# Earlier parts and picks for the next step, layer-2 weights in pieces, and all six full chunks in three passes, in a DLRM-style interaction kernel

## What was changed

Four things are moved or altered. The next step's three parts and its transposition are made after product 5 of the running step, on both ScalarE and VectorE, ahead of product 6; the next step's first pick and picks 0 and 1 are placed on TensorE ahead of layer 1's chunk 5, and pick 2 ahead of chunk 6. `copy_first` of the next step moves ahead of `copy_x1`. The weights of layer 2 are loaded in four pieces, each released by another step's `hi_ready`, with the dense layers' weights after them. Chunks 5 and 6 join the chunks in three passes, each with a high part on ScalarE and a low part on VectorE.

```diff
-SPLIT = (0, 1, 3, 4)
+SPLIT = (0, 1, 3, 4, 5, 6)
...
+        W1_LOADS, W1_FIELDS = 4, 10
+        WEIGHT_LOADS = 7
...
-            sp.wait_ge(hi_ready, 2)
-            sp.dma_start(w1_sb[:, :, :], w1.rearrange("(m n) o -> n m o", n=NO)).then_inc(weights_loaded, 16)
+            for i in range(W1_LOADS):
+                sp.wait_ge(hi_ready, i + 1)
+                m = slice(i * W1_FIELDS, min((i + 1) * W1_FIELDS, NF))
+                sp.dma_start(w1_sb[:, m, :], w1.rearrange("(m n) o -> n m o", n=NO)[:, m, :]).then_inc(w1_loaded, 16)
+            sp.wait_ge(hi_ready, W1_LOADS + 1)
             sp.dma_start(weights[:, WT1_AT:WT2_AT]...
+            sp.wait_ge(hi_ready, W1_LOADS + 2)
             sp.dma_start(weights[:, WT2_AT:WTD_AT]...
...
+            pick_first(0)
+            pick(0, 0)
+            pick(0, 1)
+            pick(0, 2)
+            pe.wait_ge(ws_ready, 4)
             for s in range(STEPS):
-                pick_first(s)
-                pick(s, 0)
-                pick(s, 1)
-                pick(s, 2)
-                if s == 0:
-                    pe.wait_ge(ws_ready, 4)
                 fill(s, 0)
...
                 layer1(s, 4)
                 fill(s, 6)
+                if s + 1 < STEPS:
+                    wait_made(s, 5)
+                    pick_first(s + 1)
+                    pick(s + 1, 0)
+                    pick(s + 1, 1)
                 layer1(s, 5)
+                if s + 1 < STEPS:
+                    wait_made(s, 6)
+                    pick(s + 1, 2)
                 layer1(s, 6)
...
+            copy_first(0)
             for s in range(STEPS):
-                copy_first(s)
                 round_high(s, 0)
...
                 round_high(s, 5)
-                end_fill(s, 5)
-                round_high(s, 6)
                 if s + 1 < STEPS:
                     part_high(s + 1)
                     part_mid(s + 1)
+                end_fill(s, 5)
+                round_high(s, 6)
                 end_fill(s, 6)
+                if s + 1 < STEPS:
+                    copy_first(s + 1)
                 copy_x1(s)
...
                     multiply_fields(s, c)
                     if c:
                         take_low(s, c - 1)
+                    if c == 5 and s + 1 < STEPS:
+                        prepare(s + 1)
                 take_low(s, CHUNKS - 1)
-                if s + 1 < STEPS:
-                    prepare(s + 1)
                 spread_x(s)
```

More of the change, by code:

```diff
@@ L200, in build @@
         consts_loaded = sem("consts_loaded")
+        w1_loaded = sem("w1_loaded")
         weights_loaded = sem("weights_loaded")
@@ L233, in build @@
         CONSTS = 3
-        WEIGHT_LOADS = 8
+        W1_LOADS, W1_FIELDS = 4, 10
+        WEIGHT_LOADS = 7
         def split_count(n):
@@ L368, in layer2 @@
                     if g == 0:
-                        pe.wait_ge(weights_loaded, 16 * WEIGHT_LOADS)
+                        pe.wait_ge(w1_loaded, 16 * W1_LOADS)
                     pe.wait_ge(prod_ready, 2 * GROUP * (g + 1))
@@ L384, in top_layers @@
                 if i == 0:
+                    pe.wait_ge(weights_loaded, 16 * WEIGHT_LOADS)
                     pe.wait_ge(outs_ready, TOPS[u][0][-1] + 1)
```

## What the kernel has to compute

```python
e = stack([tbl_f[ids[:, f]] for f in range(39)], axis=1)      # (1024, 39, 16)
X0 = Xi = e
for W in (W0, W1):                                            # (39*39, 128), (39*128, 128)
    z = einsum('bmd,bnd->bdmn', X0, Xi)
    z = z.reshape(B, D, 39 * Xi.shape[1])
    Xi = einsum('bdp,po->bod', z, W)
    res.append(Xi)
z = sum(concatenate(res, axis=1), axis=-1)                    # (1024, 256)
h = concatenate([z, dense_ctx], axis=1)
h = maximum(h @ W_top1 + b_top1, 0)
h = maximum(h @ W_top2 + b_top2, 0)
y = h @ W_top3                                                # (1024, 1)
```

## Where the time went without the edit

| what | value |
| --- | --- |
| time, median of 3 runs (lowest, highest) | 480.76 us (479.38, 481.17) |
| profiled execution: its own time, its span | 478.89 us, 477.1 us |
| TensorE (matmuls) busy | 424.6 us, 89% |
| VectorE busy | 321.5 us, 67% |
| ScalarE busy | 233.7 us, 49% |
| GpSimd busy | 308.3 us, 65% |
| gathers (320): first of step 2, last one | 30.03 us, 407.57 us |
| start of the cast of the gathered rows, steps 2 and 31 | 47.88 us, 435.59 us |
| TensorE, one step: three-pass chunk 4 starts, float32 chunks 5 and 6 start | 279.68 us, 280.48 us |
| VectorE, first product of a step, steps 20 and 29 | 283.75 us, 414.22 us |
| VectorE, seventh product of a step and the low part before it start | 279.45 us, 278.84 us |
| granted TensorE clock, mean | 0.979 |

### One profiled run, no edit

How to read it: one execution, slowest core, us unless ns; L and a number is a source line. 1 busy time by engine, 2 the same in 40 slices (tenths; PEclk the granted TensorE clock), 3 DMA queues, 4 the chain that set the end, 5 groups by cost and what they waited for, 6 DMA issues and landing times. The chain is left out here.

```text
span 477.1 us, 6870 instructions
## 1 busy us (share of the span) xinstructions
PE 424.6 (89%) x2406; PEld 278.6 (58%) x2436; DVE 321.5 (67%) x522; ACT 233.7 (49%) x437; POOL 308.3 (65%) x324
## 2 busy tenths in 40 slices
PE   4386788999897999999899999999899999999997
PEld 1053444666465656666466655666566666666696
DVE  2375888887876774687787774577787775477500
ACT  1133555556553554555655554455565555455422
POOL 5777777777777777777777777777777777100000
PEclk9769799999999999999999999999999999999999
DMA  5029101000000100000010000000000100000000
GB/s 144 6 58 266 9 7 8 6 8 7 8 7 7 8 6 7 8 9 7 6 8 8 7 8 6 8 6 9 6 9 7 8 7 8 2 1 1 1 1 0
DMA packets 13852, 8.40 MB, mean 18 GB/s; under 512 B 6517, under 2 KB 11898, under 8 KB 13818
## 3 DMA queue, kind: packets, MB, share of 16 engines
q0 software_dynamic: 10240, 2.58, 7.1%
q1 hardware_dynamic: 3578, 5.39, 4.0%
HBM read 7.94 MB, written 0.00 MB: 17 GB/s over the span
## 5 line engine op out<-in xcount | busy, mean ns | idle before, releaser
L294 POOL DMA_INDIRECT emb<-in_tables,rows_at x320 | 308.1, 963 | 100.0 <-issue 96.3
L632 DVE TENSOR_TENSOR products<-z_ps,first 128x512 f32<-128x512 f32 x224 | 150.9, 686 | 23.3 <-PE z_ps L308 20.9
L647 DVE TENSOR_TENSOR low<-products,high 128x512 fp32r<-128x512 f32 x128 | 88.4, 691 | 37.3 <-ACT high L510 34.3
L510 ACT CAST high<-products 128x512 fp32r<-128x512 f32 x128 | 79.5, 621 | 27.5 <-DVE products L632 27.5
L376 PE MATMUL l_ps<-prod,w_sb 128*128 128x128 f32 x624 | 79.1, 278 | 0.6 <-issue 0.6
L376 PEld LDWEIGHTS l_ps<-prod,w_sb 128*128 128x128 f32 x624 | 75.0, 192 | 5.3 <-issue 4.8
L308 PE MATMUL z_ps<-x,select 64*128 64x512 bf16 (+1 forms) x219 | 47.5, 397 | 20.2 <-DVE x L622 15.1
L531 ACT COPY prod<-prod_ps 128x640 f32<-128x640 f32 x64 | 44.4, 694 | 38.8 <-PE prod_ps L360 38.8
L325 PE MATMUL x_ps<-high,ws_h 128*128 128x512 f32 x128 | 62.6, 489 | 0.3
L330 PE MATMUL x_ps<-products,ws_a 128*128 128x512 f32 x128 | 60.5, 594 | 0.0
L360 PE MATMUL prod_ps<-xb,x1t 64*128 64x160 f32 x512 | 52.7, 325 | 4.6 <-ACT x1t L522 4.5
(11 more groups left out here) (56 smaller groups left out, 375.0 us busy)
## 6 DMA issues: line engine op xcount, KB each, us to landing
emb<-in_tables,rows_at POOLq DMA_INDIRECT x320, 2.4
weights<-in_wt SPq DMA_DIRECT2D x2, 512.0 KB, 9.9
select_f<-in_select SPq DMA_DIRECT2D x1, 512.0 KB, 3.5
ws_a<-in_w0a SPq DMA_DIRECT2D x1, 448.0 KB, 4.9
ws_b<-in_w0b SPq DMA_DIRECT2D x1, 448.0 KB, 6.4
idx<-in_ids SPq DMA_DIRECT2D x1, 140.0 KB, 6.3
eye<-in_eye SPq DMA_DIRECT2D x1, 64.0 KB, 3.2
dense_sb<-in_dense SPq DMA_DIRECT2D x1, 64.0 KB, 6.6
```

The source lines that it names most:

```text
L294: pool.indirect_dma_start(emb[0:rows, s % EMBS, j, :], None, tables, bass.IndirectOffsetOnAxis(ap=rows_at[0:rows, s, j:j + 1].bitcast(U32) ...
L510: nc.scalar.copy(high[:, i % len(SPLIT), :], products[:, n % RING, :]).then_inc(split_high, 1)
L632: nc.vector.tensor_tensor(products[:, n % RING, :].rearrange("p (b d) -> p b d", d=D), z_bank(c)[:, :].rearrange("p (d b) -> p b d", d=D), ...
L647: nc.vector.tensor_tensor(low[:, i % len(SPLIT), :], products[:, n % RING, :], high[:, i % len(SPLIT), :], ALU.subtract).then_inc(split_lo ...
```

## Timing with the edit

Run time went up by 7.4%.

The changed kernel takes 515.11 us (median; 513.48 to 516.98) against 480.07 us before, a ratio of 1.074 with a 95% interval of 1.068 to 1.080. The profiled execution took 516.98 us, its span is 515.2 us and its mean granted TensorE clock 0.947, where it was 0.979 before.

What follows compares the result with a forecast made beforehand. The prediction took a ring of handovers between TensorE, ScalarE and VectorE to bound the kernel. It summed 26 + 4 - 3 + 1 = 28 us, less a little for overlap, to reach 507 us, range 492 to 516.

Steps and rivals of the forecast that it cites:

- ring of handovers: TensorE, ScalarE and VectorE hand over in turn; said to take 12.58 us in a step with a layer-2 fill before the change.
- the cheaper chunks: Chunks 5 and 6 on TensorE: three passes of about 0.7 us each against 1.88 for two, saving 0.4 to 0.5 a step.
- VectorE's wait for the first picks: VectorE's wait in a step, 0.47 us, which the change was forecast to take away.
- the new ring: Handovers of a changed step with a layer-2 fill: 7.25, 1.24, 2.38, about 1.3 and about 1.7 us, together 13.9, 1.3 more.
- 20 such steps: Steps with a layer-2 fill, forecast to cost 26 us in all.
- the two casts: Casts of chunks 4 and 5 on ScalarE, ahead of the next step's parts, forecast at 1.24 us.
- from the transposition's end to the next fill: Product 6 and low part 5, about 1.3 us; then layer 1's chunk 5, pick 2 and chunk 6, about 1.7.
- The three later steps without a fill: Forecast to cost about 1.4 us each, VectorE alone then needing 11.45 us and 1.3 of waits.
- VectorE's busy time in a step with a fill: VectorE's own work in a step, forecast to go from about 10.15 to 11.45 us.
- The weight load: Its delay at step 2 was said to be mostly taken up again while early steps wait for gathers.
- Steps with dense layers: Three steps near 22 us, bound by TensorE, forecast to give back about 1 us each.
- The last step: The step that ends the kernel, forecast to cost 1 us more.

## Afterwards

### Why the prediction was right

The change was forecast to make the kernel slower, at 507 us with a range of 492 to 516, and it took 515.11 us, near the upper end. The direction and the mechanism held. The size was met in part by luck: one term was too large and another was missing, and they go against each other.

**The main cause: a ring of handovers between three engines, made longer.** In a step that also holds a piece of layer 2 (a layer-2 fill) the kernel before needed 12.59 us, the changed one 13.66 us. No engine is full in the changed one: VectorE is busy for 11.26 us of the 13.66, and TensorE waits 1.1 us for the next step's transposition (291.65 to 292.75 in the step shown) and 0.4 us for a low part. Each engine waits in turn for the one before it. In the kernel before, TensorE was nearly full in such a step: with only the weight load changed, it was busy for 12.30 of 12.59 us. So there was little waiting of TensorE to take away. The change put the next step's parts (a cast, a subtraction, a cast, a subtraction and the transposition, 2.4 us with their waits) between products 5 and 6, and made layer 1's last two chunks wait for what follows the transposition: product 6, the low part of chunk 5, then the cast and the low part of chunk 6. The parts began 0.98 us sooner than before, and the stretch from the end of the transposition to the next fill grew by 2.04 us. With the clock kept up by four added matmuls a step, the kernel took 502.65 us, so the ring accounts for about 22 us of the 35. That the place in the ring counts, and not the sum of the work, is shown by a kernel with all the work of the changed one in which two casts were taken out of the chain ahead of the transposition: its steps took 12.92 us and the kernel 492.18 us. Work does cost where it stands in the ring, as the next paragraph shows.

**Both parts of the change lengthen the ring, and they do not add up.** The new order alone gave 13.21 us a step and 496.0 us; the three passes for chunks 5 and 6 alone gave 13.31 us and 495.61 us. The first adds no work, the second adds two casts and two low parts, one of which pushes the transposition back by 0.72 us. The sum of the two growths would be 1.34 us a step, the changed kernel has 1.07: on top of the new order the three passes cost 0.46 us and not 0.72. Laid beside the kernel with the new order alone, the cast of chunk 5 adds 0.52 us ahead of the parts, the parts take 0.22 less (2.40 against 2.62), TensorE begins chunk 5 0.45 later after the transposition (1.22 us against 0.77), since it needs its low part, and then takes 0.29 less to the next fill (1.75 against 2.04). That last is what the cheaper chunks gave back: each went from 0.94 us to about 0.7. VectorE's wait for the first picks, 0.47 us, was gone too, but TensorE waited for the transposition and the low part instead. The Trainium skill, "FP8 and Floating Point Precision", section "TensorE Precision Notes", says that true float32 takes four passes through the array; the traces agree, 0.94 us for a float32 chunk against 0.23 us between the starts of back-to-back passes.

**The term that was too large.** The prediction put the new ring at 13.9 us, 1.3 more than before, and 26 us for 20 such steps. It was 13.67 on the rows of one step: the two casts follow each other in 1.04 us instead of 1.24 (they overlap), and the rest was met closely, 2.40 us for the parts (2.38 forecast) and 2.97 from the transposition's end to the next fill (3.0). Most of the 20 steps grew by 1.07 us and the three that follow a step with dense layers by 0.8; step 9, 14.58 us before, became 0.9 us shorter. With the clock kept up, the 20 together took 19.2 us more. The three later steps without a fill grew by 1.17, 1.17 and 0.79 us, where 1.4 had been forecast. VectorE's busy time in a step with a fill went from 9.99 to 11.26 us; the forecast had 10.15 to 11.45, the same growth from a start that was a little high.

**The term that was missing.** The prediction had no term for the clock, as if it stayed as before. It did not. TensorE's wait for the transposition grew, from about 0.3 us to 1.1 us in a step with a layer-2 fill and to 1.4 us in a step without, and the granted clock fell to its lower level, 1.2 GHz, mostly for stretches of 3.4 us: in each of steps 1 to 5, where the kernel before had one such stretch of 7 us, and in steps 9, 14, 17, 22 and 25. The last five falls began within about 2 us after that wait at the end of the step before; three of those steps had no fill, two had one. The four added matmuls a step kept it at 2.4 GHz and gave back 12.5 us (515.11 to 502.65). Neither half of the change by itself did this in the later steps: with either alone the granted clock was 1.00 in every stretch from 66 us on. Such a fall is not tied to these waits alone, though. The kernel with only the weights in pieces had one in step 20, which took 21.43 us instead of 19.85, and the one with two casts taken out of the chain had one in step 12, right after 6.9 us in which TensorE was busy for 6.36. What besides TensorE's waits brings it on stays open. The Trainium skill, "TensorE: Matmul & The Clock Gate", section "Part 1: The HAM clock gate", says that the array's clock is throttled by default and that activity releases it. The traces agree in that the grant fell to 0.52 after 10.5 us with about 7.7 us of work on TensorE, and stayed full from step 1 on once matmuls filled the wait. The falls in steps 12 and 20 just named are not accounted for by it. The longest single wait in those 10.5 us was 1.4 us.

**The weight load.** The prediction held that the late gathers of step 2 are mostly taken up again. With the load in pieces alone the kernel took 480.74 us against 480.29: step 2 ended 3.1 us earlier and nothing of it was left by step 5. In steps 3 and 4 ScalarE waited 2.6 and 3.4 us for the gathered rows, as the prediction had it, and step 5 lost 1.6 us at a lower mean grant (0.88), which it had not foreseen.

**Steps with dense layers.** These were forecast to give back 1 us each. They gave nothing: 19.8 us from one `spread_x` (VectorE's last instruction of a step) to the next in both kernels, and the step after them 0.8 us longer. The last step with the closing layers behind it, forecast to cost 1 us, took 39.4 us against 39.2, in the kernel with the clock kept up.

### What to carry to other kernels

When no engine's busy time explains a step, write down the ring of handovers that closes one step on the next, with durations from the trace, and judge a reordering by what it puts inside that ring; "earlier in program order" can mean "ahead of something that everyone waits for". The links always add up to the step; compare them one by one with those of the kernel before. Saving work on the busiest engine gained nothing here, since the same edit added a link elsewhere. Where a change makes TensorE wait a little more in each step, look at the granted clock beside the step time: here the two losses came together, 22 and 12.5 us, and had different cures.

### What the runs showed of the hardware

The granted clock fell although TensorE's single waits were short, up to 1.4 us in the stretch before one such fall; 3.4 us at half the clock made a step of 13.66 us about 1.6 us longer. Four matmuls of 512 columns per step, 1.04 us in all, with no use for the result, put into the wait of 1.1 to 1.4 us, prevented it and made the kernel 12.5 us faster. Once, the grant fell right after 6.9 us in which TensorE was busy for 6.36, so a busy engine alone did not rule it out.
